# Half a batch of additive attention in blocks of 1024 queries, keys added on VectorE and GpSimd, exponentials in pairs

**Profiler page.** The page is one execution under the profiler, slowest core; times in us unless marked ns, Lnnn a source line. Parts: engine busy times, 40 slices in busy tenths (PEclk is TensorE's granted clock), DMA queues, the critical chain, the costliest instruction groups (busy, mean ns, idle before and its releaser), DMA issues. The chain is left out here.

```text
span 5558.8 us, 116112 instructions
## 1 busy us (share of the span) xinstructions
PE 4966.9 (89%) x50839; PEld 1449.1 (26%) x50839; DVE 2669.8 (48%) x3559; ACT 4878.4 (88%) x4187; POOL 2022.1 (36%) x1643
## 2 busy tenths in 40 slices
PE   6999988999999989999999979999999986666747
PEld 2222222222222232222222232222222231111113
DVE  8864456543445476543545476543545471000142
ACT  0129989999999989999999989999999989999960
POOL 1466521126555511125555511125555521111110
PEclk8999989999999989999999989999999988888887
DMA  0000000000000010000000010000000010000028
GB/s 31 13 17 9 13 31 1 1 9 9 15 11 17 9 54 1 2 9 9 15 11 17 9 54 1 2 9 9 15 11 17 9 58 1 1 1 1 6 108 298
DMA packets 39592, 126.84 MB, mean 23 GB/s; under 512 B 4464, under 2 KB 5424, under 8 KB 31984
## 3 DMA queue, kind: packets, MB, share of 16 engines
q1 hardware_dynamic: 38272, 119.03, 6.3%
q10 hardware_dynamic: 816, 0.39, 0.0%
HBM read 89.85 MB, written 29.56 MB: 21 GB/s over the span
## 5 line engine op out<-in xcount | busy, mean ns | idle before, releaser
L899 ACT ACTIVATE tanh_slots<-query_part,key_part 128x2048 f32<-128x2048 f32 (+41 forms) x3072 | 4149.3, 1429 | 93.4 <-PE ps L971 92.6
L971 PE MATMUL ps<-tanh_slots,packed 128*32 128x512 f32 (+2 forms) x18432 | 2078.1, 588 | 339.2 <-ACT tanh_slots L899 299.9
L853 POOL TENSOR_TENSOR context_and_exp_sums<-context_and_exp_sums,exp_scores 128x512 f32<-128x512 f32 (+3 forms) x544 | 642.3, 1202 | 1825.0 <-ACT exp_scores L911 1394.7
L971 PEld LDWEIGHTS ps<-tanh_slots,packed 128*32 128x32 f32 x18432 | 571.0, 114 | 1737.4 <-issue 966.0
L1360 DVE TENSOR_REDUCE row_max_parts<-ps 128x1 f32<-128x1024 f32 x512 | 608.1, 1220 | 349.0 <-PE ps L956 332.5
L1384 DVE TENSOR_TENSOR _tokens_second_and_probs<-ps,e_and_minus_max 128x1024 f32<-128x1024 f32 x342 | 417.9, 1222 | 695.7 <-PE ps L956 393.1
L1220 DVE TENSOR_TENSOR context_and_exp_sums<-context_and_exp_sums,ps 128x512 f32<-128x512 f32 (+3 forms) x544 | 340.8, 636 | 741.5 <-PE ps L947 741.2
L947 PE MATMUL ps<-_tokens_second_and_probs,asm_tokens 128*32 128x512 f32 x5472 | 650.5, 596 | 0.9 <-ACT _tokens_second_and_probs L916 0.9
L867 POOL TENSOR_TENSOR conv_prob_sums<-conv_prob_sums,_tokens_second_and_probs 128x512 f32<-128x512 f32 x320 | 413.3, 1291 | 653.1 <-ACT _tokens_second_and_probs L916 650.9
L916 ACT ACTIVATE _tokens_second_and_probs<-_tokens_second_and_probs 128x1024 f32<-128x1024 f32 x342 | 360.1, 1053 | 281.4 <-DVE _tokens_second_and_probs L1384 280.3
L956 PE MATMUL ps<-e_and_minus_max,e_twice 64*32 64x512 f32 x8192 | 526.7, 600 | 67.8 <-DVE row_max_parts L1360 59.6
(11 more groups left out here) (165 smaller groups left out, 2614.6 us busy)
## 6 DMA issues: line engine op xcount, KB each, us to landing
y_scratch<-residual_chunks SPq DMA_DIRECT2D x64, 256.0 KB, 2.0
tanh_slots<-in_wg SPq DMA_DIRECT2D x16, 1024.0 KB, 11.1
residual_chunks<-y_scratch SPq DMA_DIRECT2D x63, 256.0 KB, 2.7
residual_chunks<-in_x SPq DMA_DIRECT2D x32, 256.0 KB, 2.7
e_and_minus_max<-p_scratch SPq DMA_DIRECT2D x32, 256.0 KB, 3.3
query_part<-in_x SPq DMA_DIRECT2D x4, 1024.0 KB, 4.9
normed_tokens_first<-in_x SPq DMA_DIRECT2D x4, 1024.0 KB, 7.0
p_scratch<-e_twice SPq DMA_DIRECT2D x4, 1024.0 KB, 6.8
```

The costliest lines, as they stand in the source:

```text
L853: pool.tensor_tensor(dst, dst, src, ALU.add).then_inc(s_ds, 1)
L899: nc.scalar.activation(S[:, 4 * (R % 2) + k, q:SUP], F[:, SUP * blk.s + q:SUP * blk.s + SUP], ACT.Tanh, bias=keypart(blk.b, kg, kg + 1)).t ...
L971: last = mm(PS[32 * k:32 * k + 32, t, off:CHUNK], w2k[:, g, :], S[:, 4 * (R % 2) + k, CHUNK * t + off:CHUNK * t + CHUNK], start=(g == 0), ...
```

**Starting point.**

- time, median of 3 runs: 5564.12 us (5562.87 to 5567.81)
- the profiled execution: 5560.79 us, span 5558.8 us
- TensorE busy: 4966.9 us, 89%
- ScalarE busy: 4878.4 us, 88%
- VectorE busy: 2669.8 us, 48%
- GpSimd busy: 2022.1 us, 36%
- tanh (L899), 3072 instructions: 4149.3 us busy, 93.4 us idle before them
- exponentials of the scores (L911), 576 instructions: 302.1 us busy, 37.0 us idle before them

**Task.**

```python
def conv(x, w1, b1, a1, w2, b2, a2, wa, ba, aa):   # N, C, HW = 4, 128, 4096
    e1, e2, asm = conv1x1_prelu(x, w1, b1, a1), conv1x1_prelu(x, w2, b2, a2), conv1x1_prelu(x, wa, ba, aa)
    score = softmax(einsum('nci,ncj->nij', e1, e2), axis=2)
    return einsum('nij,ncj->nci', score, asm)
...
def attn(x, W1, b1, w2, b2):                       # x: 4 x 4096 x 128, A = 16
    f = einsum('bih,ha->bia', x, W1[:h])
    g = einsum('bjh,ha->bja', x, W1[h:])
    t = tanh(f[:, :, None, :] + g[:, None, :, :] + b1)
    scores = einsum('bija,a->bij', t, w2[:, 0]) + b2[0]
    flag = tril(ones((n, n)), -1)
    e = exp(scores) * flag
    return einsum('bij,bjh->bih', e / (sum(e, -1) + 1e-10), x)
...
x = x + conv(group_norm(x), ...)
t = to_tokens(x)
t = t + attn(layer_norm(t), ...)
t = t + ffn(layer_norm(t), ...)                    # top 8 tokens for each of 64 experts
```

**Patch.**

- The first half batch (batch 0, s=0) and the last (batch 3, s=1) are worked in blocks of 1024 queries: first all key blocks for the lower 1024 queries (h=0), then for the upper ones (h=1). The others keep 2048.
- In the first half batch the lower half uses banks 0 and 1 alone. Its tanh waits for two chunks of queries and keys, not four, and its scores wait for a quarter of the row maxima. The row maxima after the first quarter use one pair of banks (2, 3), so that one has to be read before the next is made.
- In the last half batch VectorE (2 or 3 of 4 units, in turn) and GpSimd (the others) add the key to the queries in the buffers, and one ScalarE instruction takes the tanh of all four units in place. The start of a row no longer depends on the unit there, so diagonal blocks have a few more columns.
- Exponentials, products, and sums of the scores work on two banks at once (1024 queries). There are two buffers of 1024 for the exponentials, where there were three of 512.
- L4, L5, Ea and Ev are split on TensorE into four column groups; L5 has 2 x 4 products of 128x32, not 8 of 128x128. The buffers' zeroing is no longer waited for by TensorE.
- The planner gets new ranks, and spans for the new shapes.

```diff
+WIDE = 1024
...
-NEB = 3
+NEB = 2
...
-         ("w1b", 8 * 128), ("w2k", 4 * 32), ("ba", 128), ("b12", 1), ("a12", 1), ("b1", 1), ("b2", 1),
+         ("w1b", 2 * 32), ("w2k", 4 * 32), ("ba", 128), ("b12", 1), ("a12", 1), ("b1", 1), ("b2", 1),
...
+def halved(b, s):
+    return (b, s) in ((0, 0), (BATCH - 1, 1))
+
+
 class Block:
 
-
-    def __init__(self, n, b, s, jb, first):
-        self.n, self.b, self.s, self.jb, self.first = n, b, s, jb, first
+    def __init__(self, n, b, s, jb, h):
+        self.n, self.b, self.s, self.jb, self.h = n, b, s, jb, h
         self.rel = jb - SBLK * s
-        self.diag = self.rel // PER if self.rel >= 0 else None
-        self.ts = list(range(0 if self.diag is None else self.diag, PER))
-        self.before = {}
-
-    def off(self, t):
-        return max(0, BLK * self.rel - CHUNK * t) if self.rel >= 0 else 0
+        self.added = (b, s) == (BATCH - 1, 1)
+        self.base = 0 if h is None else WIDE * h
+        self.end = SUP if h is None else WIDE * h + WIDE
+        self.hs = [0, 1] if h is None else [h]
+        self.pair, self.earlier, self.before, self.opens = {}, {}, {}, {}
+
+    def lo(self, g=0):
+        return max(self.base, BLK * self.rel + (8 * g if self.added else 0))
 
     def start(self, k, g):
-        return max(0, 8 * (16 * self.jb + 4 * k + g) - SUP * self.s)
-
-
-def key_order(s):
-    return list(range(SBLK * (s + 1)))
+        return max(self.base, BLK * self.rel + 32 * k + 8 * g)
+
+    def ts(self, g=0):
+        return list(range(self.lo(g) // CHUNK, self.end // CHUNK))
+
+    def part(self, h):
+        return max(self.lo(), WIDE * h), WIDE * h + WIDE
+
+    def bank(self, t):
+        return 2 * self.pair[t // 2] + t % 2
+
+    def diag(self, h):
+        return self.rel >= 0 and WIDE * h <= BLK * self.rel < WIDE * h + WIDE
...
 def all_blocks():
-    out = []
+    out, latest, done, turn = [], {}, {}, 0
     for b in range(BATCH):
         for s in range(2):
-            for i, jb in enumerate(key_order(s)):
-                x = Block(len(out), b, s, jb, i == 0)
-                for t in x.ts:
-                    old = [y.n for y in out if t in y.ts]
-                    x.before[t] = old[-1] if old else None
+            kinds = [(jb, None) for jb in range(SBLK * s + SBLK)]
+            if halved(b, s):
+                kinds = [(jb, 0) for jb in range(SBLK * s + SBLK // 2)] + [(jb, 1) for jb in range(SBLK * s + SBLK)]
+            for jb, h in kinds:
+                x = Block(len(out), b, s, jb, h)
+                x.hs = [k for k in x.hs if x.lo() < WIDE * k + WIDE]
+                if h is None:
+                    x.pair = {k: k for k in x.hs}
+                elif (b, s, h) == (0, 0, 0):
+                    x.pair = {0: 0}
+                else:
+                    x.pair, turn = {h: turn}, 1 - turn
+                for k in x.hs:
+                    x.earlier[k] = latest.get(x.pair[k])
+                    latest[x.pair[k]] = (x.n, k)
+                    x.before[k] = done.get(k)
+                    x.opens[k] = x.before[k] is None or (out[x.before[k]].b, out[x.before[k]].s) != (b, s)
+                    done[k] = x.n
                 out.append(x)
+    return out
+
+
+class Round:
+
+    def __init__(self, r, x, g):
+        self.r, self.x, self.g, self.before = r, x, g, []
+        self.slot = self.side = 0
+        self.vunits = 2 + r % 2
+
+    def cols(self):
+        a = WIDE * self.side - self.x.base
+        return slice(a + self.x.lo(self.g), a + self.x.end)
...
+def all_rounds(blocks):
+    out, at, used = [], 0, {}
+    for x in blocks:
+        for g in range(4):
+            R = Round(len(out), x, g)
+            R.slot, R.side = at // 2, at % 2
+            for i in range(2 if x.h is None else 1):
+                q = (at + i) % 4
+                if q in used and used[q] not in R.before:
+                    R.before.append(used[q])
+                used[q] = R.r
+            at = (at + (2 if x.h is None else 1)) % 4
+            out.append(R)
...
-    TILED = {"TR": 1, "C": 1, "PV": 1, "F2a": 1, "FAa": 1, "QK": 2, "M": 2}
-    DRAIN = 0.16
+    TILED = {"TR": 1, "C": 1, "PV": 1, "F2a": 1, "FAa": 1, "L4": 1, "L5": 1, "Ea": 1, "Ev": 1, "QK": 2, "M": 2}
+    DRAIN = 0.2
+    RANK = {("DVE", "C"): -6, ("DVE", "Ea"): -0.5, ("DVE", "Ev"): 0.5, ("DVE", "F1"): -5.5, ("DVE", "F3"): 12.5,
+            ("DVE", "FAa"): 7.5, ("DVE", "FAd"): 4.5, ("DVE", "L2"): 4.5, ("DVE", "M"): 8, ("DVE", "g1"): 4,
+            ("PE", "G3"): 0, ("PE", "L3"): 7, ("PE", "L4"): 5.5, ("PE", "L5"): 4, ("PE", "M1"): 8, ("PE", "PV"): 11,
+            ("PE", "g3"): 3.5, ("PE", "g4"): 5.5, ("POOL", "A"): 0}
+    KEEP = 0.0
...
+def max_ahead(b, m):
+
+    return 2 if b or m < NPAIR // 4 else 1
+
+
 def max_banks(b, m):
 
-    return (4 + 2 * (m % 2)) if b else 2 * (m % 2)
+    if b:
+        return 4 + 2 * (m % 2)
+    return 2 * (m % 2) if m < NPAIR // 4 else 2
...
+        free = [("PE", "TR", q, PER - 1 if rounds[q].x.h != 0 else 1) for q in R.before]
+        if not x.added:
             for k in range(UNITS):
                 behind = [prior_t]
-                if k == 0 and R >= 2:
-                    behind.append(("PE", "TR", R - 2, PER - 1))
-                if k == 0 and g == 0 and x.first:
-                    behind.append(("DVE", "L5", x.b, PER * x.s + PER - 1))
-                prior_t = put("ACT", "T", (R, k), 0.19 + 0.833e-3 * (SUP - x.start(k, g)), behind, 4)
-            for t in x.ts:
-                w = (CHUNK - x.off(t)) / CHUNK
-                behind = [prior_t, prior_tr]
-                if g == 0 and t == x.ts[0]:
-                    behind += [("DVE", "C", x.before[u], u) for u in x.ts if x.before[u] is not None]
-                prior_tr = put("PE", "TR", (R, t), 0.01 + 0.86 * w, behind, 2)
-    for i, (n, t) in enumerate(es):
-        x = blocks[n]
-        w = (CHUNK - x.off(t)) / CHUNK
-        behind = [("PE", "TR", 4 * n + 3, t), prior_e]
-        if i >= NEB:
-            behind += [("PE", "C") + es[i - NEB], ("POOL", "D") + es[i - NEB]]
-        prior_e = put("ACT", "E", (n, t), 0.10 + 0.43 * w, behind, 1)
-        done = [prior_e]
-        if t == x.diag:
-            done.append(put("DVE", "K", (n, t), 0.3, [prior_e], 0))
-        put("PE", "C", (n, t), 0.02 + 0.86 * w, done, 3)
-        behind = [("PE", "C", n, t)]
-        if x.before[t] is not None:
-            behind.append(("DVE", "C", x.before[t], t))
-            if x.first:
-                y = blocks[x.before[t]]
-                behind.append(("DVE", "FAd", y.b, y.s, t))
-        put("DVE", "C", (n, t), 0.05 + 0.6 * w, behind, 1)
-        behind = list(done)
-        if x.before[t] is not None:
-            behind.append(("POOL", "D", x.before[t], t))
-            if x.first:
-                y = blocks[x.before[t]]
-                behind.append(("PE", "FAa", y.b, y.s, t))
-        put("POOL", "D", (n, t), 0.05 + 1.25 * w, behind, 2)
+                if k == 0:
+                    behind += free + [("DVE", "L5", x.b, PER * x.s + x.end // CHUNK - 1)]
+                prior_t = put("ACT", "T", (r, k), 0.19 + 0.833e-3 * (x.end - x.start(k, g)), behind, 4)
+        else:
+            w = x.end - x.lo(g)
+            behind = free + [("DVE", "L5", x.b, PER * x.s + x.end // CHUNK - 1)]
+            parts_ = [put("DVE", "A", (r,), R.vunits * (0.5 + 0.45e-3 * w), behind, 1.5),
+                      put("POOL", "A", (r,), (UNITS - R.vunits) * (0.2 + 1.2e-3 * w), behind, 1)]
+            prior_t = put("ACT", "T", (r, 0), 0.1 + 0.833e-3 * UNITS * w, [prior_t] + parts_, 4)
...
+        def slots_free(eng, R):
+
+            for q in R.before:
+                eng.wait_ge(s_tr, at["tr", (q, rounds[q].x.end // CHUNK - 1)])
+
+        def inputs_ready(eng, x):
+
+            eng.wait_ge(s_wf, at["wf", ("L5", x.b, PER * x.s + x.end // CHUNK - 1)])
+
+        def add_keys(eng, R, units):
+
+            x, c = R.x, R.cols()
+            for k in units:
+                kg = 16 * x.jb + 4 * k + R.g
+                yield eng(S[:, UNITS * R.slot + k, c], F[:, SUP * x.s + x.lo(R.g):SUP * x.s + x.end], keypart(x.b, kg, kg + 1))
+
+        def scores(x, h):
+
+            lo, hi = x.part(h)
+            return PS[:, 2 * x.pair[h]:2 * x.pair[h] + 2, :].rearrange("p a b -> p (a b)")[:, lo - WIDE * h:hi - WIDE * h]
+
+        def exps(x, h):
+
+            lo, hi = x.part(h)
+            return EB[:, o.es[x.n, h] % NEB, lo - WIDE * h:hi - WIDE * h]
...
+            def A(r):
+                R = rounds[r]
+                slots_free(pool, R)
+                inputs_ready(pool, R.x)
+                for last in add_keys(lambda y, z, key: pool.tensor_scalar(y, z, 1.0, key, ALU.mult, ALU.add), R, range(R.vunits, UNITS)):
+                    pass
+                last.then_inc(s_ap, 1)
...
-            def T(R, k):
-                blk, g = blocks[R // 4], R % 4
-                if k == 0 and R >= 2:
-                    act.wait_ge(s_tr, at["tr", (R - 2, PER - 1)])
```

(147 more changed lines are left out.)

146 lines of the change are left out of this document (80 added, 66 removed).

**Effect.** The kernel now needs 1.3% less time.

The changed kernel takes 5495.82 us, the median of 4 runs (5491.96 to 5498.93), against 5565.97 us before (4 runs timed with it, 5562.87 to 5572.63). The ratio is 0.9872, 95% interval 0.9855 to 0.9889: 1.3% faster, about 70 us. The forecast was 5469 us with a range of 5395 to 5540 us.

The account below looks back on a forecast made before the run. TensorE was taken as full until 556 us, ScalarE as the bound from about 417 us until the last tanh. Savings of 33 + 22 + 30 + 10 = 95 us took 5564 to about 5469 us, range 5395 to 5540 us.

Parts of the forecast that it names:

- The last half batch is bound by ScalarE, and fewer instructions are worth 33 us there: Last half batch, ScalarE: 512 tanh instructions become 224, taking off 43 us; wider diagonals give back about 10, leaving 33 us.
- The fixed cost was put at 0.15 us: Tanh on ScalarE: 1998 and 1053 ns over 2048 and 1024 columns leave 0.108 us fixed; the 1.88 us pace suggested 0.15.
- the wider diagonals: Last half batch, diagonal blocks: their additional columns were to give back about 10 us of the 43 us saved.
- VectorE and GpSimd have room and keep ahead: Last half batch: GpSimd and VectorE, used for 40.21 and 22.44 of 277 us before, should keep ahead of ScalarE.
- The named way to the other side: Last half batch runs at GpSimd's pace through slow key additions or mutual hold-ups: 5620 us; slower by over 0.2% had 0.10.
- Paired exponentials save 0.127 us each, 22 us after discounts: ScalarE exponentials: 2 x 590 against 1053 ns, about 250 pairs, 32 us; 22 us after TensorE and two-buffer hold-ups.
- The earlier start is worth 30 us, because TensorE is full there, and the ranks 10 us: First half batch's earlier tanh leaves about 30 us; the cheaper L5 and new ranks take waits of some 10 us.
- 80 - 40 - 20 = 20 us: First half batch: about 80 us of early tanh, some 40 us of TensorE scores, 20 us for 128 added instructions.

**Why the prediction was right in its direction and range, and where its sum was off.**

The main cause of the 1.3% is the earlier first tanh together with the planner's new ranks. With both put back as they were the kernel took 5545.8 us, ratio 0.9967 in place of 0.9872: 53 of the 70 us (47 us by the spans). They start the last half batch 53.7 us sooner, at 4522.6 in place of 4576.3 us; without them the last half batch itself took 8.7 us less (767.9 against 776.6 us) and the end 2.4 us more, hence the 47 us. The second cause is the one tanh instruction of up to 4096 columns in place of four in the last half batch, with the keys added on VectorE and GpSimd. That stretch was bound by ScalarE before (276.59 of 277 us busy) and took 827.9 us; now it takes 776.6 us, and with this stretch alone put back as it was it took 811.0 us. So the additions are worth 34.4 us there, but they also make the end, from the last tanh on, 17.0 us longer: with them put back the kernel took 5515.43 us, ratio 0.9905, which leaves them 18 us (17 by the spans). With the same small blocks but keys as biases the stretch took 884.1 us and the kernel became slower than before (5596 us, ratio 1.005 with an interval of 1.0031 to 1.0069): the smaller blocks alone lose time.

In parts of the span, start and ranks taken at the start of the last half batch: start and ranks -53.7 us, additions -34.4 us, the end +18.8 us, and all else in the change +24.5 us ahead of the last half batch and -16.9 us in it. That makes -61.7 us.

TensorE's granted clock rose in the last half batch too, from 0.88 to 0.97. With the additions put back it was 0.88 again, so it comes with them, but it is not what shortened the stretch: that is ScalarE's own busy time, 735.9 against 798.4 us, while its waits there, most of them for TensorE, grew by 28 us.

Step by step:

- *The last half batch is bound by ScalarE, and fewer instructions are worth 33 us there.* Right, and near in size, 34.4 us, but in part by luck, since two errors balanced. The fixed cost was put at 0.15 us (its first estimate set a tanh of 2048 columns against an instruction of 1024 columns that is no tanh but an exponential of the conv attention). The spacing of tanh over 2048 and 1024 columns, 1.893 and 1.040 us, gives 0.187 us for one with a bias, and the merged one carries 0.094 us: 512 x 0.187 - 224 x 0.094 = 75 us. And 28 us of new waits of ScalarE (40.6 us with the change, 12.6 us with this stretch put back) were not in the sum: 75 - 10 for the wider diagonals - 28 = 37 us.
- *VectorE and GpSimd have room and keep ahead.* Only just. VectorE was busy 720 of 750 us from 4540 to 5290 us, GpSimd 561. Of ScalarE's waits in the stretch 14.7 us were for VectorE's additions and 26.2 us for TensorE's sums ahead of an exponential:

```profile
ACT exp_scores L1047 <- PE ps L1108: 26.2, 13, 5.5
ACT tanh_slots L1037 <- DVE tanh_slots L1346: 14.7, 13, 3.2
```

  Most of them fall in the first part, where VectorE also has the steps of the gate of batch 2 (one takes 5.14 us): ScalarE was busy 210.1 of 238 us from 4522 to 4760 us and 519.8 of 530 us after that. That the gate's steps cause them was not tested. The named way to the other side was a last half batch at GpSimd's pace. The two engines do hold each other up (last section), but it is VectorE that came near its limit, and ScalarE stayed the bound.
- *Paired exponentials save 0.127 us each, 22 us after discounts.* Mis-sized. The mean durations (590 and 1053 ns) overlap with the instruction that follows. Start to start, one of 512 columns takes 0.479 us and one of 1024 takes 0.905 us, so a pair saves 0.053 us, 14 us for 256. Issued singly again, they cost 9 us of span and 16 us by the timed ratios. That the work on two banks may also make the tanh wait longer for TensorE was counted only as a discount: with the early start and the ranks put back, the last half batch began 24.5 us later than before the change.
- *The earlier start is worth 30 us, because TensorE is full there, and the ranks 10 us.* The 30 us do not follow from the prediction's own terms, 80 - 40 - 20 = 20 us. The mechanism was right for the start: the first tanh came 152.0 us earlier, yet the first half batch ended only 15.9 us earlier (775.0 against 790.9 us). TensorE was busy 481 of the 490 us in between, and ScalarE waited 90.8 us there for the steps of the conv attention. The step that failed is to take start and ranks as separate and the ranks as small. Each alone was worth 16.4 and 13.0 us, both together 53.7 us. With the ranks of before ScalarE ran out of work for 22.6 us between the first two half batches.
- *The end was not in the sum at all.* It grew by 18.8 us, since VectorE, full of key additions, divides the last chunk but one only after them:

```profile
5297.98 0.63 DVE L1346 TENSOR_SCALAR tanh_slots<-query_part,key_part 128x104 f32<-128x104 f32 x3
5298.53 0.74 DVE L1398 TENSOR_SCALAR recip_denominator<-ps,context_epsilon 128x512 f32<-128x512 f32 x1
```

  Its store is then issued after the last tanh together with 1 MB loads of expert weights, takes 13.87 us, and its reload and gate follow. With these four VectorE steps ranked first the wait for the gate's exponential fell from 37.5 to 21.7 us and the span by 11.3 us.

The forecast's terms were 33 (additions), 22 (pairing), 30 and 10 us (start, ranks), 95 in all. In the same parts the spans show 34.4 us, 53.7 us for start and ranks, -7.6 us for all else, pairing included, and -18.8 us for the end: 61.7 us, where the timed medians give 70. So the total is too high by the rest of the change, which gives nothing where 22 us were expected, and by the end, and the larger gain of start and ranks made up for part of that by luck.

Still open: which part of the work on two banks, or of what came with it, costs the 24.5 us ahead of the last half batch; what brings the 16.9 us in it that do not come from the additions; and how far the ranks pay by their own merit or because they suit this one order. A changed rank shifts the fixed order everywhere, and no run separates that.

**What to carry to other kernels.**

Where an engine is the bound, count what it saves from start to start of its instructions, not from their mean durations, which overlap; and if the fixed cost is the prize, merge instructions without splitting the work smaller (here the split alone cost 73 us, 884.1 against 811.0 us for the stretch). When helpers are filled to prepare work for the bound engine, look at what else they did at the end of the kernel: here it took back 17 of the 34 us that the helpers had won, and a store that slipped behind bulk loads made 11 us of that. Where a planner fixes the order of work, an earlier start and the planner's ranks have to be judged together: here 16.4 and 13.0 us alone, 53.7 us together.

**What the runs showed of the hardware.**

VectorE and GpSimd slow each other. Of VectorE's 404 additions of 1024 columns, the 72 that GpSimd's additions overlapped for under 5% of their time took 0.739 us on average, while of the 180 that were overlapped for over 95% of it half took 1.6 us or more. The timelines show both (VectorE, then GpSimd in the same time; a group's count is behind the x):

```profile
4955.77 2.30 DVE L1346 TENSOR_SCALAR tanh_slots<-query_part,key_part 128x1024 f32<-128x1024 f32 x3
...
4963.41 8.40 DVE L1346 TENSOR_SCALAR tanh_slots<-query_part,key_part 128x1024 f32<-128x1024 f32 x5
```

```profile
4952.01 4.19 POOL L965 TENSOR_SCALAR tanh_slots<-query_part,key_part 128x1024 f32<-128x1024 f32 x3
4960.67 4.75 POOL L965 TENSOR_SCALAR tanh_slots<-query_part,key_part 128x1024 f32<-128x1024 f32 x3 [4.47 <-PE ps L1108]
4965.38 2.82 POOL L986 TENSOR_TENSOR context_and_exp_sums<-context_and_exp_sums,exp_scores 128x1024 f32<-128x1024 f32 x1
4968.18 7.24 POOL L965 TENSOR_SCALAR tanh_slots<-query_part,key_part 128x1024 f32<-128x1024 f32 x5
```

While GpSimd idles (4956.2 to 4960.7 us) three additions take 2.30 us; while it works, five take 8.40 us. GpSimd's own additions of keys over 1024 columns took 1.21 us when VectorE added none (7 of them) and 1.55 us beside VectorE's (165). The Trainium skill, "SBUF — State Buffer", section "Who interferes with whom", says that VectorE in its two-port modes, which tensor_scalar can enter, contends with GpSimd for one pair of ports: the instruction issued first holds the pair to its end while the other engine waits. The traces agree that both slow down; in which mode the additions ran, and which engine holds the ports when, they do not show. VectorE's 96% in the last half batch come in part from this: at 0.739 us each its 404 full additions would have taken 299 us, and they took 514.1 us busy.

The fixed cost of a ScalarE instruction differed by form: a tanh of 4096 columns in place followed the last after 3.507 us, and ones of 2048 and 1024 columns with a bias after 1.893 and 1.040 us. The last two differ by 0.853 us for 1024 columns, 0.833 ns a column. At that rate the one with a bias carries 0.187 us and the one in place 0.094 us. The exponentials from PSUM, 0.479 and 0.905 us for 512 and 1024 columns, carry 0.053 us by their own spacing.
